# Graph layer on one core: the edge stage's last six turns interleaved with the node stage's first six

**Profiler page.** One profiled execution on the slowest core, in us unless ns is written; L12 is line 12 of the kernel. 1 busy time (PEld: TensorE's weight loads), 2 busy tenths in 40 slices (PEclk: granted clock), 3 DMA queues, 4 the chain that ended last, 5 costly groups with the idle time before them and its releaser, 6 DMA issues.

```text
span 972.4 us, 22241 instructions
## 1 busy us (share of the span) xinstructions
PE 909.7 (94%) x4808; PEld 706.0 (73%) x4808; DVE 842.5 (87%) x2707; ACT 769.6 (79%) x1570; POOL 543.0 (56%) x507
## 2 busy tenths in 40 slices
PE   0699999999999999999998599999999999999996
PEld 0588888778777887787786477777777777777774
DVE  6599999998989999999997578888888888888885
ACT  0477878777778777777776389999999999999997
POOL 7577777777777777777772233333333333333331
PEclk9999999999999999999999699999999999999999
DMA  7768887777888878887873657777777777777772
GB/s 183 185 174 236 231 228 230 218 211 222 228 219 211 232 227 229 227 214 226 225 230 110 174 157 203 209 201 206 203 209 202 203 209 204 208 197 209 204 210 94
DMA packets 216761, 199.28 MB, mean 205 GB/s; under 512 B 19233, under 2 KB 172000, under 8 KB 216730
## 3 DMA queue, kind: packets, MB, share of 16 engines
q1 hardware_dynamic: 187990, 145.23, 55.4%
q0 software_dynamic: 12624, 25.92, 11.4%
q10 hardware_dynamic: 16116, 27.81, 7.7%
HBM read 145.21 MB, written 53.67 MB: 205 GB/s over the span
## 4 chain that ended last, share of the span: by engine, by line
PE 52%; POOL 28%; issue 10%; DMA 6%; DVE 3%; ACT 1%; SPq 0%; DVEq 0%; ACTq 0%
POOL src_rows L287 28%; PE src_ps L904 9%; PE hid_ps L896 9%; PE lo_ps L888 7%; PE hi_ps L888 6%; DMA src_rows<-in_x_dram,src_idx 4%; PE hid_ps L843 4%; PE hid_ps L845 3%; PE hid_ps L844 3%; PE lo_ps L837 1%; PE src_ps L825 1%; PE hi_ps L837 1%; PE spare_ps L914 1%; PE msg_ps L914 1%; PE small_ps L914 1%
## 5 line engine op out<-in xcount | busy, mean ns | idle before, releaser
L287 POOL DMA_INDIRECT src_rows<-in_x_dram,src_idx x392 | 384.8, 982 | 126.7 <-issue 114.5
L314 POOL TENSOR_TENSOR window_lo<-ewindow,window_hi 128x640 fp32r<-128x640 f32 x98 | 152.6, 1557 | 283.2 <-DVE pick L715 279.6
L665 DVE TENSOR_SCALAR pick<-place,win_row 128x284 fp32r<-128x284 f16 (+4 forms) x490 | 149.0, 369 | 5.4 <-issue 5.4
L715 DVE TENSOR_SCALAR pick<-count,ewin_node 128x264 fp32r<-128x264 f16 (+4 forms) x490 | 139.5, 353 | 4.7 <-PE lo_ps L888 4.7
L680 DVE TENSOR_TENSOR_SCAN max_T<-restart,max_T,spare_ps 128x512 f32<-128x512 bf16 x97 | 123.7, 1275 | 17.9 <-ACT spare_ps L500 16.6
L888 PE MATMUL hi_ps<-pick,window_hi 128*128 128x264 f32 (+4 forms) x490 | 129.5, 286 | 8.7 <-issue 8.7
L494 ACT ACTIVATE hid_hi<-hid_ps 128x512 fp32r<-128x512 f32 x98 | 58.8, 600 | 94.2 <-PE hid_ps L845 94.2
L837 PE MATMUL hi_ps<-pick,window_hi 128*128 128x284 f32 (+4 forms) x490 | 131.2, 286 | 0.8 <-DVE window_lo L669 0.8
L837 PE MATMUL lo_ps<-pick,window_lo 128*128 128x284 f32 (+4 forms) x490 | 129.0, 299 | 0.0
L888 PE MATMUL lo_ps<-pick,window_lo 128*128 128x264 f32 (+4 forms) x490 | 128.6, 295 | 0.0
L904 PE MATMUL src_ps<-hid_T,u 128*128 128x512 f32 x196 | 106.0, 623 | 1.7 <-DVE max_T L722 1.0
(11 more groups left out here) (139 smaller groups left out, 2152.7 us busy)
## 6 DMA issues: line engine op xcount, KB each, us to landing
ewindow<-msg_rows SPq DMA_DIRECT2D x98, 330.0 KB, 3.9
window<-in_x_dram SPq DMA_DIRECT2D x98, 320.0 KB
msg_rows<-max_rows ACTq DMA_DIRECT2D x98, 264.0 KB
x_T<-in_x_cols_dram SPq DMA_DIRECT2D x98, 256.0 KB, 3.2
out_dram<-out_rows SPq DMA_DIRECT2D x97, 256.0 KB, 3.3
place<-place_rows SPq DMA_DIRECT2D x98, 128.0 KB
restart<-restart_rows SPq DMA_DIRECT2D x98, 128.0 KB
src_rows<-in_x_dram,src_idx POOLq DMA_INDIRECT x392
```

The costliest lines, as they stand in the source:

```text
L287: pool.indirect_dma_start(out=src_rows[:, slot, q, :], out_offset=None, in_=x[:, :], in_offset=bass.IndirectOffsetOnAxis(ap=src_idx[:, c, ...
L314: pool.tensor_tensor(window_lo[:, slot % 2, :, :], ewindow[:, slot, :, 0:D], window_hi[:, slot, :, :].bitcast(F32), ALU.subtract).then_inc ...
L665: last = dve.tensor_scalar(pick[:, two, at], place[:, slot, first:end], win_row[:, tile:tile + 1], None, ALU.is_equal)
L715: last = dve.tensor_scalar(pick[:, two, at], count[:, first:end], ewin_node[:, two, tile:tile + 1], None, ALU.is_equal)
```

**Old kernel.**

- time, median of 3 runs: 973.79 us (972.58 to 974.87)
- the profiled execution: time, span: 974.47 us, 972.4 us
- TensorE (PE) busy: 909.7 us, 94%
- VectorE (DVE) busy: 842.5 us, 87%
- ScalarE (ACT) busy: 769.6 us, 79%
- GpSimd (POOL) busy: 543.0 us, 56%
- chain that ended last: PE 52%, POOL 28%, issue 10%, DMA 6%, DVE 3%

**Task.**

```python
msg_in = concatenate([h[src], h[dst], w[:, None]], axis=1)
msg = relu(msg_in @ W1 + b1) @ W2 + b2
agg = segment_max(msg, dst, num_segments=n)
agg = where((deg > 0)[:, None], agg, 0)
upd_in = concatenate([h, agg], axis=1)
y = relu(upd_in @ U1 + c1) @ U2 + c2
out = layernorm(x + y)
```

**Change tried.** Six turns (NC to NC + 5, where only the later steps of the edge pipeline still have chunks) run together with the node pipeline's turns 0 to 5: in each, every engine first takes its edge steps and then its node steps. VectorE counts the beginnings in edge turn NC - 6, TensorE turns them in NC - 5, and VectorE keeps them in NC - 4. SyncE issues the first four window loads ahead of its turn NC; they wait for the first 12 chunks' row stores only, and the wait for all stores stands ahead of window 8. The node steps that write shared tiles or banks first wait for the last edge chunk's use of them (`s_picked`, `s_msg`, `s_rows`, `s_max` at NC).

```diff
     PAIRS = 8
     SLOTS = 4
+    JOINT = 6
+    FIRST_ROWS = 12
...
+        def turn(stages, t, turn_slot, tail):
+            for lag, step in stages:
+                c = t - lag
+                if isinstance(t, int) and not 0 <= c < NC:
+                    continue
+                step(c, (turn_slot - lag) % SLOTS, tail if isinstance(c, int) and c == NC - 1 else P)
+        def turns(eng, stages, first, end, tail, at):
             depth = max(lag for lag, _ in stages)
             head = SLOTS * (-(-(depth + SLOTS) // SLOTS))
             rest = head + (NC - SLOTS - head) // SLOTS * SLOTS
-            def turn(t, turn_slot):
-                for lag, step in stages:
-                    c = t - lag
-                    if isinstance(t, int) and not 0 <= c < NC:
-                        continue
-                    step(c, (turn_slot - lag) % SLOTS, tail if isinstance(c, int) and c == NC - 1 else P)
-            for t in range(head):
-                turn(t, t % SLOTS)
+            for t in range(first, head):
+                turn(stages, t, t % SLOTS, tail)
             with eng.Fori(head, rest - SLOTS + 1, SLOTS) as t:
                 for k in range(SLOTS):
-                    turn(t + k, k)
-            for t in range(rest, NC + depth):
-                turn(t, t % SLOTS)
+                    turn(stages, t + k, k, tail)
+            for t in range(rest, end):
+                if t in at:
+                    at[t]()
+                turn(stages, t, t % SLOTS, tail)
+        def pipelines(eng, edge_stages, node_stages, at):
+            turns(eng, edge_stages, 0, NC, P, at)
+            for i in range(JOINT):
+                if NC + i in at:
+                    at[NC + i]()
+                turn(edge_stages, NC + i, (NC + i) % SLOTS, P)
+                turn(node_stages, i, i % SLOTS, TAILP)
+            turns(eng, node_stages, JOINT, NC + max(lag for lag, _ in node_stages), TAILP, {})
+        def pipeline(eng, stages, tail):
+            turns(eng, stages, 0, NC + max(lag for lag, _ in stages), tail, {})
         def tiles(eng, step):
...
@@ -307,9 +321,8 @@
                     pool.wait_ge(s_ehi, c + 1)
                     pool.nop(nofuse=True)
                     pool.wait_ge(s_epick, c + 1)
-                    if later(c, 2):
-                        pool.nop(nofuse=True)
-                        pool.wait_ge(s_epicked, c - 1)
+                    pool.nop(nofuse=True)
+                    pool.wait_ge(s_epicked, c - 1) if later(c, 2) else pool.wait_ge(s_picked, NC)
                     pool.nop(nofuse=True)
                     pool.tensor_tensor(window_lo[:, slot % 2, :, :], ewindow[:, slot, :, 0:D],
                                        window_hi[:, slot, :, :].bitcast(F32), ALU.subtract).then_inc(s_elo, 1)
...
@@ -379,19 +392,25 @@
                         sp.wait_ge(s_max, c - SLOTS + 1)
                     sp.dma_start(restart[:, slot, :], restart_rows[bass.ds(c, 1), :].to_broadcast([P, CH])).then_inc(s_restart_in[slot], 16)
-                pipeline(sp, [(0, load), (1, load_weights), (2, load_restarts)])
-                sp.wait_ge(s_beyond, 16)
-                for two in range(2):
-                    sp.wait_ge(s_rows_out[two], 16 * (NC // 2))
-                sp.wait_ge(s_ebase, 1)
+                def load_first_messages():
+                    sp.wait_ge(s_beyond, 16)
+                    for two in range(2):
+                        sp.wait_ge(s_rows_out[two], 16 * FIRST_ROWS // 2)
+                    sp.wait_ge(s_ebase, 1)
+                    for c in range(SLOTS):
+                        load_rows(c, c)
                 def load_messages(c, slot, parts):
-                    if later(c, SLOTS):
-                        sp.wait_ge(s_elo, c - SLOTS + 1)
-                        sp.wait_ge(s_enode, c - SLOTS + 1)
+                    if not later(c, SLOTS):
+                        return
+                    if isinstance(c, int) and c == 2 * SLOTS:
+                        for two in range(2):
+                            sp.wait_ge(s_rows_out[two], 16 * (NC // 2))
+                    sp.wait_ge(s_elo, c - SLOTS + 1)
+                    sp.wait_ge(s_enode, c - SLOTS + 1)
+                    load_rows(c, slot)
+                def load_rows(c, slot):
                     first = sp.value_load(bases[0:1, bass.ds(c + NC, 1)], min_val=0, max_val=ROWS - WIN)
                     sp.dma_start(ewindow[:, slot, :, :], msg_rows[bass.ds(first, WIN), :].rearrange("(k p) f -> p k f", p=P)).then_inc(s_ewindow_in[slot], 16)
...
-                pipeline(sp, [(0, load_messages), (1, load_x_columns), (8, store_out)], tail=TAILP)
+                pipelines(sp, [(0, load), (1, load_weights), (2, load_restarts)],
+                          [(0, load_messages), (1, load_x_columns), (8, store_out)], at={NC: load_first_messages})
...
@@ -513,12 +533,12 @@
                     act.dma_start(msg_rows[bass.ds(c * CH, CH), :].rearrange("(p q) f -> p (q f)", q=Q),
                                  max_rows[:, slot % 2, :, :].rearrange("p q f -> p (q f)")).then_inc(s_rows_out[slot % 2], 16)
...
                 def split_ewindow(c, slot, parts):
                     act.wait_ge(s_ewindow_in[slot], landed(c, slot, SLOTS))
                     if later(c, SLOTS):
                         act.wait_ge(s_epicked, c - SLOTS + 1)
+                    elif not later(c, 2):
+                        act.wait_ge(s_picked, NC)
                     act.activation(window_hi[:, slot, :, :], ewindow[:, slot, :, 0:D], ACT.Copy).then_inc(s_ehi, 1)
...
-                pipeline(act, [(3, agg_columns), (6, deviation), (7, normalise), (0, split_ewindow), (3, update_hidden)], tail=TAILP)
+                pipelines(act, [(4, messages), (1, src_columns), (2, hidden), (0, split_window), (1, dst_columns), (5, message_rows), (6, store)],
+                          [(3, agg_columns), (6, deviation), (7, normalise), (0, split_ewindow), (3, update_hidden)], at={})
             def general():
...
-                pipeline(dve, [(4, run_maximum), (1, src_rest), (2, hidden_rest), (0, pick_columns), (5, node_column)])
-                dve.wait_ge(s_found, 16)
-                own(dve.tensor_scalar(below[:, :], found[:, :], bound[:, 0:1], None, ALU.is_lt))
-                own(dve.tensor_reduce(in_row[:, :], below[:, :], AX.X, ALU.add))
-                dve.scalar_tensor_tensor(out=start[:, :], in0=row_f[:, :], scalar=float(CH), in1=in_row[:, :],
-                                         op0=ALU.mult, op1=ALU.add).then_inc(s_start, 1)
-                dve.wait_ge(s_ebase_T, 1)
-                dve.tensor_copy(bases[:, NC:2 * NC], small_ps[0:1, 0:NC]).then_inc(s_ebase, 1)
+                def find_starts():
+                    dve.wait_ge(s_found, 16)
+                    own(dve.tensor_scalar(below[:, :], found[:, :], bound[:, 0:1], None, ALU.is_lt))
+                    own(dve.tensor_reduce(in_row[:, :], below[:, :], AX.X, ALU.add))
+                    dve.scalar_tensor_tensor(out=start[:, :], in0=row_f[:, :], scalar=float(CH), in1=in_row[:, :],
+                                             op0=ALU.mult, op1=ALU.add).then_inc(s_start, 1)
+                def keep_starts():
+                    dve.wait_ge(s_ebase_T, 1)
+                    dve.tensor_copy(bases[:, NC:2 * NC], small_ps[0:1, 0:NC]).then_inc(s_ebase, 1)
                 def end_nodes(c, slot, parts):
                     dve.wait_ge(s_ewindow_in[slot], landed(c, slot, SLOTS))
...
-                    if later(c, 2):
-                        dve.wait_ge(s_epicked, c - 1)
+                    dve.wait_ge(s_epicked, c - 1) if later(c, 2) else dve.wait_ge(s_picked, NC)
                     for tile, first, end, at in banded(EBANDS):
                         last = dve.tensor_scalar(pick[:, two, at], count[:, first:end], ewin_node[:, two, tile:tile + 1], None, ALU.is_equal)
...
-                pipeline(dve, [(1, end_nodes), (6, factors), (1, pick_ends), (6, shifts), (4, residual), (5, statistics), (5, moments)], tail=TAILP)
+                pipelines(dve, [(4, run_maximum), (1, src_rest), (2, hidden_rest), (0, pick_columns), (5, node_column)],
+                          [(1, end_nodes), (6, factors), (1, pick_ends), (6, shifts), (4, residual), (5, statistics), (5, moments)],
+                          at={NC - 6: find_starts, NC - 4: keep_starts})
             def general():
...
-                pipeline(pe, [(2, layer_1), (1, pick_rows), (5, turn_maxima), (3, layer_2), (0, turn_rows)])
-                pe.wait_ge(s_start, 1)
-                pe.transpose(small_ps[0:1, 0:NC], start[:, 0:1], ident[0:NC, 0:NC]).then_inc(s_ebase_T, 1)
+                def turn_starts():
+                    pe.wait_ge(s_start, 1)
+                    pe.transpose(small_ps[0:1, 0:NC], start[:, 0:1], ident[0:NC, 0:NC]).then_inc(s_ebase_T, 1)
                 def pick_ends(c, slot, parts):
...
-                        pe.wait_ge(s_ebase, 1)
```

(14 more changed lines are left out.)

**Estimate beforehand.** Around the hand-over, a drain, a round trip through memory and a refill were taken to set the end. Terms: 12.6 - 1 + 1 - 1 - 0.5 = 11.1 us, so 962.7 us; range 959.0 to 967.5.

**Outcome.** Run time went down by 1.1%.

| | before | after |
|---|---|---|
| time, median of 7 runs each | 972.58 us (968.69 to 976.31) | 962.66 us (960.39 to 965.78) |
| ratio after / before, 95% interval | | 0.9893 (0.987 to 0.9916) |
| the profiled execution: time, span | 974.47 us, 972.4 us | 963.20 us, 961.0 us |

The change makes the kernel 1.07% faster: 10.4 us by the ratio, 8.2 to 12.6 us by its interval.

The account below looks back on a forecast made before the run.

Parts of the forecast that it names:

- the four small ones: Terms beside the 12.6 us: leftover edge steps -1, clock +1, search -1, a late gather held back -0.5 us.
- 12.6 us, VectorE's first node instruction right behind its last hidden remainder: At the hand-over, VectorE may begin node chunk 0 at 529.6 us instead of 542.24 us, 12.6 us earlier.
- The list of what stood in the gap: Between TensorE's last edge product (530.59 us) and first node pick (545.72 us): last row store, search for beginnings, first loads.
- 1 us lost to leftover edge steps: In the ramp of node products, two scans and turned maxima left over fill waits, at perhaps 1 us.
- 1 us back from the clock: First 6 us of node products lost some 2 us to a clock near 0.5; a shorter gap returns 1 us.
- 1 us lost to the search in a nearly full VectorE: The search, whose reduce alone takes 0.69 us, now delays a nearly full VectorE: 1 us lost.
- 0.5 us lost to a gather held back by the early loads: Early loads, 1.3 MB near 508 to 515 us with DMA 0.48 busy, may hold back a late gather: 0.5 us.

**Why the prediction was right, and which of its steps missed.**

The forecast was 962.7 us, 11.1 us less than before; measured were 962.66 us in the median and 10.4 us (8.2 to 12.6) by the ratio. Direction, range, size and the main mechanism were right; of the five terms that made the sum the first carried all, and the four small ones, which came to -1.5 us together, were not all as forecast. That the median meets the forecast to 0.04 us is luck: the forecast set out from 973.79 us, and the kernel before had a median of 972.58 us in the comparison.

**The main cause.** The 10.4 us come from the hand-over between the stages: TensorE's first node pick (the first product that picks message rows for nodes) stood 24.65 us behind its last transposition of source rows and stands 11.99 us behind it after the change, 12.66 us nearer. Parts of the change, run alone or together, show how that number is made up:

| what is changed | last transposition to first pick | nearer by | time, ratio to before |
|---|---|---|---|
| nothing | 24.65 us | | |
| search ahead only | 24.65 us | 0.00 | 1.0021 (0.9994 to 1.0047) |
| first loads not held until the last store, only | 23.84 us | 0.81 | 1.0009 (0.999 to 1.0028) |
| both, turns one behind the other | 17.91 us | 6.74 | 0.9947 (0.993 to 0.9965) |
| both, and six turns joined (the change) | 11.99 us | 12.66 | 0.9893 (0.987 to 0.9916) |

The search and the last row store gated the first load side by side, so removing either bared the other, 0.81 us earlier at most; only both together take the trip through memory out of the gap. The other half (5.92 us) is the fixed order within each engine: with the windows already loaded, VectorE still finished all edge turns first, so that its first node instruction stood 6.51 us behind the start of its last hidden remainder in place of 0.65 us, and in them waited 1.78 us for a row store. Joined turns without the early loads were not run.

**12.6 us, VectorE's first node instruction right behind its last hidden remainder (the step of the edge stage that writes the low part of the hidden layer): right.** VectorE started node chunk 0 without a wait, 0.65 us behind the start of that remainder in place of 13.54 us, and the first pick followed 3.53 us later, as it had before (3.48 us). Both came 1.0 us later in the span than forecast (530.60 and 534.13 us for 529.6 and 533.1), as the edge stage ended 1.07 us later in this execution.

**The list of what stood in the gap: half right.** The prediction named last store, search and first loads as if in a row. Moving the search alone brought the first pick 0.00 us nearer. The sum did not rest on that, since it was taken from the two ends of the gap.

**1 us lost to leftover edge steps, 1 us back from the clock: together nothing, as forecast; each by estimate larger.** From the first pick to the update product of node chunk 3, here called the ramp, TensorE took 20.31 us before and 20.54 us after. The clock did not stay up in the profiled execution: 0.87 and 0.71 in the mean of the stretches 532 to 536 and 536 to 540 us, so part of them ran at the lower level, 1.2 GHz. Over the whole ramp the granted clock (third figure from the end) was 0.85 in the mean before and 0.92 after:

```profile
545.72:566.03 20.31, 19.35 (x84) 14.59 (x85) 12.18 (x44) 12.73 (x21) 6.90 (x5) 0.85 0.51 140
534.13:554.67 20.54, 19.51 (x93) 14.24 (x93) 15.11 (x48) 13.06 (x23) 6.92 (x5) 0.92 0.49 145
```

An estimate that lets all of the ramp scale with the clock makes that 3.0 and 1.6 us lost to it, so 1.4 us came back, and the leftover edge steps took some 1.6 us. The other traces point the same way. With search and loads ahead but the turns one behind the other the ramp took 19.11 us at 0.91 in the mean, although its first pick fell into a stretch at 0.50 (546 to 550 us); with the change and its first loads one turn later it took 19.73 us at 1.00. Length times clock is 17.3 to 17.6 us in the four traces without joined turns, 18.9 and 19.7 us in the two with them.

One place where the leftovers cost is seen in the trace after on ScalarE, whose copy of the first picked rows (L548) stands behind an edge copy (L528) that waits for TensorE's transposition of maxima, itself queued behind the picks:

```profile
537.02 0.60 ACT L528 ACTIVATE max_rows<-row_ps 128x512 f32<-128x512 f32 x1 [2.79 <-PE row_ps L893]
...
537.51 0.59 ACT L548 ACTIVATE src_hi<-hi_ps 128x512 fp32r<-128x512 f32 x1
```

**1 us lost to the search in a nearly full VectorE: not seen in the trace, not excluded by the times.** Around the search at 491.88 to 493.27 us TensorE was busy for 10.00 of 10 us (490 to 500), and its next wait, 0.34 us at 501.05, was for a gather. The prediction let a busy engine's extra work count fully without asking what TensorE then waits for: in this stretch that is the gathers. With only the search moved the ratio was 1.0021 (0.9994 to 1.0047), which leaves room for the 1 us.

**0.5 us lost to a gather held back by the early loads: not settled.** The loads were issued from 509.84 us on; the stretch 510 to 520 us shows the DMA engines' busy share at 1.05 in place of 0.48, and TensorE waited 1.27 us for the gather of chunk 95, in place of 0.82:

```profile
509.84 4.66 SPq L415 DMA_DIRECT2D ewindow<-msg_rows  x4
...
512.32 0.66 PE L847 MATMUL src_ps<-ident,src_rows 128*128 128x128 f32 x4 [1.27 <-DMA src_rows<-in_x_dram,src_idx]
```

With the loads issued one turn later that wait was gone, but TensorE then waited 0.76 us for the gather of chunk 97, and the kernel was not faster (964.19 against 962.66 us). In the traces of all six kernels (before, after and the four variants) the end of the edge stage moved with the gathers: the last one started at 515.3 to 523.6 us, and TensorE's last transposition of source rows followed 3.9 to 5.6 us behind it. The three with early loads have the latest ends, 522.14 to 529.20 us against 520.10 to 521.07 in the others, so a cost of the loads is not excluded. Against it, in the trace after no gather instruction took over 0.97 us once the loads had been issued, and the two longest in the trace with the latest end, 2.79 and 2.94 us, had begun before its first load was issued, the second 0.35 us before. From the last transposition of source rows to the update product of node chunk 3 the trace after is 12.43 us shorter, its span 11.4 us; whether the missing 1.07 us, by which the edge stage ended later, have anything to do with the change stays open.

On the store's landing: the Trainium skill ("DMA: Bandwidth & Descriptors", section "Anatomy of one DMA — SWDGE (gpsimd) path") puts most of a DMA's fixed 2 us down to confirming that the last byte has landed. The landing of 2.25 us for the last 264 KB of rows is of that size, though the section describes transfers issued by GpSimd and this one was issued by ScalarE; how much of it was confirming no run here separates.

**What to carry to other kernels.**

Measure a hand-over between two pipelined stages from the last unavoidable product of the first to the first of the second, and take every step of the first stage that each engine's fixed order puts ahead of the second into the path: preloading alone was worth about half here, and the other half came only from letting the new stage's steps in between the old one's. Where two waits gate the same load, removing one buys at most the difference between them (0.00 and 0.81 us here). Compare such parts by a distance between two instructions inside the trace when the whole time scatters by more than the part is worth.

**What the runs showed of the hardware.**

- Single indirect gathers of 128 rows of 512 bytes, 0.95 us as a rule, took up to 2.94 us on GpSimd now and then, in kernels with and without the early loads; two such within 5 us held the gathers up by 3.8 us in one execution, whose last transposition of source rows came at 529.20 us, against 520.10 to 525.25 in the other traces. What lengthened them was not looked into.
- The granted clock's return differs between executions at the same point of the span: with the first pick at 545.7 us both in the kernel before and with only the search moved, 550 to 554 us ran at 0.77 in the first and at 1.00 in the second, and the 20.31 us from that pick to the update product of node chunk 3 were 1.01 us shorter in the second. Where TensorE idled for 1.63 us ahead of the first pick after the change, the clock fell (mean 0.71 from 536 to 540 us); where it idled for 1.64 us, with the loads one turn later, it did not (1.00 from 534 to 542 us).
